# Scores of two kinds side by side in TensorE's row strips, and gelu as one function, in a gated cross-attention kernel

## The chip, the cores and the metric

The kernel runs on one core of a Trainium2 chip. The metric is the device time of one execution, in microseconds.

## The reference, cut to what matters

Four layers over x (4 lanes of 256 tokens by 128). Each layer adds a gated cross-attention (16 heads of 8, keys and values from ctx) and then a gated mixture of 8 experts.

```python
scores = jnp.einsum('bhqd,bhkd->bhqk', qh, kh) / jnp.sqrt(jnp.float32(D_K))
attn = jax.nn.softmax(scores, axis=-1)            # masks: layers 0, 1; a band of 4: layer 2; time decay: layer 3
x = x + tanh(g_xattn[l]) * out_projection(attn @ v)
# experts, top 2 of 8 (layer 3: top 1), 128 -> 512 -> 128
# layer 0: relu(h @ W1) @ W2
# layer 1: 0.5*y*(1 + tanh(0.79788*(y + 0.044715*y**3))) @ w_proj, with y = h @ w_fc + b_fc
# layer 2: (silu(h @ w1) * (h @ w3)) @ w2, 128 -> 128 -> 128, and a ninth, shared expert
# layer 3: relu(h @ W1 + b1) @ W2
x = x + tanh(g_ffn[l]) * experts(layernorm(x))
```

## The kernel before

The work is cut into 16 phases, one for each layer and lane (phase n is layer n // 4, lane n % 4). Phases are pipelined over 18 slots: in slot i the attention of phase a = i runs beside the experts of phase f = i - 2. Experts of layer 0 therefore run in slots 2 to 5, of layer 1 in slots 6 to 9, of layer 2 in slots 10 to 13, of layer 3 in slots 14 to 17. Slots 0 and 1 have no experts, slots 16 and 17 no attention. A slot is 10 steps, s = 0 to 9. The order on every engine is written out by hand: each engine runs the same two loops (slots, steps) and works off its own list strictly in that order; semaphores hold the engines together.

In a slot the attention does, for two heads at each step 0 to 7:

- first scores (max_scores, L584): query rows by keys, into PSUM smax. Each head lies in a strip of 32 partitions, so a product has 32 rows of weights. VectorE adds the mask and takes the row maximum (reduce_max, L1065), after each odd step it splits the maxima of four heads in two parts (split_max), TensorE turns them (turn_max, L604) and VectorE adds them to the queries (add_max, L1094, semaphore qm_ready).
- second scores (exp_scores, L617): a bias product (mask, band or decay) and then keys by shifted queries, into PSUM sexp, for the heads of step s - 2. ScalarE takes their exponential (exponentials, L867, semaphore exp_done), and TensorE multiplies by the values (times_v). The next second scores wait for exp_done, since sexp is one buffer.
- then the sums are copied (ScalarE, copy_sums) and turned (turn_sums), divided (VectorE, heads_out), turned again (turn_heads), copied (copy_heads, ScalarE) and projected (out_project).
- at steps 8 and 9 come the projections of the next phase: kv_project, turn, q_project, spread_k, spread_q, with copies by ScalarE (high_part, copy_turned, copy_q_stack) and VectorE between them. There too the experts' input of the phase before is turned (hbank) and its router's logits are made.

The experts: expert e is projected up one step ahead (up, L688, PSUM hbank), turned into hidden units by ScalarE (hidden_units, L900; layer 1 also uses VectorE and gelu_tanh), projected down in the step after (down, L717, PSUM ybank) and summed by VectorE (add_expert, semaphore y_acc). In layer 1 the gelu is taken apart: ScalarE makes the pre-activation and its square (L924), VectorE combines them (L1210), ScalarE takes the tanh (L936), VectorE multiplies (L1219).

In a step of a slot with experts TensorE does: first scores of s, down(s - 1), up(s + 1), a step of the sums (sum_step), turn_max after an odd step, second scores of s - 2; in layer 2 the up comes last. From slot 2 on the turned maxima go to smax, the buffer of the first scores, so that the first scores of an even step wait for qm_ready (L593).

## Time and profile before

| | us |
|---|---|
| median of 3 runs | 873.36 (869.87 to 876.31) |
| the profiled execution, its own time | 869.51 |
| its span, the part that the profile shows | 867.8 |

The profile page gives busy time by engine, the chain of work that ended last and the costliest groups. The trace behind it is read in four ways here: stretches (busy time of each engine, and the granted clock of TensorE), the timeline (one line for each run of equal instructions: start, duration from the first start to the last end, engine, line, operation, count, and in brackets how long the engine idled before and who released it), groups by line and shape, and waits. Matmuls are pipelined: they overlap, and their ends are modelled. Nearly all matmuls carry L534, a helper, so they are told apart by the tile that they write.

### The profile page before, as it was taken

What the parts mean: (1) busy time and instruction counts of PE and PEld (TensorE: products, weight loads), DVE (VectorE), ACT (ScalarE), POOL (GpSimd) and SP (SyncE); (2) the same over time, 40 slices, a digit from 0 to 9 for tenths busy, and PEclk for the clock granted to TensorE, in tenths of its full rate; (3) what the DMA queues carried; (4) which work ended last, traced back from release to release, by engine and by line L of the source; (5) the groups of instructions that cost most, each with busy time, mean ns of one, the idle gap of its engine ahead of it and who ended that gap; (6) DMA issues with size and microseconds to landing.
All of it is one profiled execution on the core that took longest, in us unless ns stands there. A gap on an engine that the chain in (4) does not pass through costs nothing.

```text
span 867.8 us, 18220 instructions
## 1 busy us (share of the span) xinstructions
PE 761.7 (88%) x6290; PEld 615.0 (71%) x6320; DVE 597.8 (69%) x2468; ACT 439.1 (51%) x898; POOL 100.7 (12%) x164
## 2 busy tenths in 40 slices
PE   3567999999999798898888988889797999999997
PEld 2343687878787676676777875667565678888987
DVE  4657566666567798895896978967787875665232
ACT  1252545344445697795886863423233354545443
POOL 4757111010000000000010000101010100000000
PEclk9976999999999999998999998967899999999999
DMA  6645001000001130000000000100000000000000
GB/s 164 194 129 147 26 2 37 14 2 2 1 2 49 49 99 2 0 2 2 2 1 2 1 2 26 50 1 2 1 1 1 2 1 2 7 3 2 7 8 7
DMA packets 22154, 22.74 MB, mean 26 GB/s; under 512 B 3104, under 2 KB 15920, under 8 KB 22064
## 3 DMA queue, kind: packets, MB, share of 16 engines
q1 hardware_dynamic: 22064, 21.57, 8.9%
q8 instruction: 53, 0.87, 0.4%
q14 instruction: 37, 0.30, 0.1%
HBM read 21.04 MB, written 0.52 MB: 25 GB/s over the span
## 4 chain that ended last, share of the span: by engine, by line
PE 61%; DVE 16%; ACT 10%; issue 8%; DMA 2%; SPq 2%; POOL 1%; ACTq 0%; DVEq 0%
PE ybank L534 18%; PE hbank L534 16%; PE smax L534 10%; PE sexp L534 9%; PE cbank L534 6%; DVE smax L1078 4%; ACT gelu_t L924 4%; ACT pre_act L924 3%; DVE hidden L1219 3%; DVE acc L1248 2%; PE cbank L662 1%; DMA up_in<-in_up_w 1%; DVE row_max L1078 1%; DVE qm_stack L1098 1%; ACT probs L877 1%
## 5 line engine op out<-in xcount | busy, mean ns | idle before, releaser
L877 ACT ACTIVATE probs<-sexp 128x1024 f32<-128x1024 f32 x96 | 99.0, 1031 | 101.1 <-PE sexp L534 98.7
L534 PE MATMUL ybank<-down_a,hidden 128*128 128x128 f32 x1024 | 129.4, 279 | 1.6 <-DVE acc L1248 1.6
L534 PEld LDWEIGHTS ybank<-down_a,hidden 128*128 128x128 f32 x1024 | 119.2, 192 | 8.2 <-issue 2.3
L534 PE MATMUL hbank<-normed_hi,up_hi 128*128 128x256 f32 x384 | 116.2, 303 | 4.8 <-ACT gelu_t L924 4.1
L1078 DVE CUSTOM_DVE_ANT_0 smax<-smax,mask 128x256 f32<-128x256 f32 x224 | 88.0, 454 | 38.5 <-PE smax L534 30.9
L534 PE MATMUL hbank<-normed_lo,up_hi 128*128 128x256 f32 x384 | 107.8, 281 | 0.0
L534 PE MATMUL hbank<-normed_hi,up_lo 128*128 128x256 f32 x384 | 107.7, 281 | 0.0
L1248 DVE SCALAR_TENSOR_TENSOR acc<-ybank,gate_use,acc 128x128 f32<-128x128 f32 x224 | 67.8, 344 | 43.8 <-PE ybank L534 43.4
L534 PEld LDWEIGHTS hbank<-normed_hi,up_hi 128*128 128x128 f32 x384 | 72.5, 189 | 12.1 <-issue 8.7
L534 PE MATMUL ybank<-down_b,hidden 128*128 128x128 f32 x512 | 66.4, 284 | 7.5 <-issue 7.1
L534 PEld LDWEIGHTS hbank<-normed_lo,up_hi 128*128 128x128 f32 x384 | 72.5, 189 | 0.0
L534 PEld LDWEIGHTS hbank<-normed_hi,up_lo 128*128 128x128 f32 x384 | 72.3, 188 | 0.0
L1078 DVE DVE_READ_ACCUMULATOR2_ANT row_max<- 128x1 f32 x512 | 71.4, 139 | 0.0
L534 PE MATMUL smax<-k_stack,q_stack 32*128 32x256 f32 x480 | 63.7, 342 | 8.5 <-DVE qm_stack L1098 3.7
L914 ACT ACTIVATE hidden<-hbank,hid_bias 128x256 f32<-128x256 f32 x128 | 50.1, 475 | 41.2 <-PE hbank L534 41.2
L534 PEld LDWEIGHTS ybank<-down_b,hidden 128*128 128x128 f32 x512 | 61.5, 197 | 12.0 <-issue 11.0
L534 PEld LDWEIGHTS sexp<-qm_stack,k_stack 32*128 32x128 f32 x512 | 40.7, 196 | 40.5 <-issue 33.1
L534 PE MATMUL sexp<-qm_stack,k_stack 32*128 32x256 f32 x512 | 68.2, 346 | 0.0
L534 PE MATMUL cbank<-probs,v_cols 128*32 128x256 f32 (+1 forms) x1024 | 67.4, 383 | 0.0
L924 ACT ACTIVATE pre_act<-hbank,hid_bias 128x256 f32<-128x256 f32 x128 | 54.2, 483 | 19.4 <-DVE hidden L1219 15.3
L1078 DVE CUSTOM_DVE_ANT_0 smax<-smax,decay 128x256 f32<-128x256 f32 x128 | 50.4, 454 | 19.1 <-PE smax L534 18.8
L413 POOL TENSOR_SCALAR attn_var_eps<-attn_mean_var 128x2 f32<-128x2 f32 x16 | 3.6, 223 | 508.7 <-DVE attn_mean_var L997 508.5
(200 smaller groups left out, 1475.3 us busy)
## 6 DMA issues: line engine op xcount, KB each, us to landing
up_in<-in_up_w SPq DMA_DIRECT2D x24, 256.0 KB, 2.7
pre_act<-in_mask SPq DMA_DIRECT2D x16, 256.0 KB, 2.8
glu_w<-in_glu_w SPq DMA_DIRECT2D x3, 512.0 KB, 5.4
x<-in_x SPq DMA_DIRECT2D x4, 128.0 KB, 2.5
ctx_t<-in_ctx_t SPq DMA_DIRECT2D x4, 128.0 KB, 2.7
out<-x SPq DMA_DIRECT2D x4, 128.0 KB, 1.8
wk<-in_wk SPq DMA_DIRECT2D x1, 256.0 KB, 3.2
wv<-in_wv SPq DMA_DIRECT2D x1, 256.0 KB, 3.6
```

Source lines behind the costliest of these rows:

```text
L413: pool.tensor_scalar(ln.var_eps[:, :], ln.mean_var[:, :, 1], EPS, None, ALU.add)\
L534: return nc.tensor.matmul(o, lhs, rhs, **kw)
L662: last = nc.tensor.transpose(cbank[:, (2 * t + g) * P:(2 * t + g + 1) * P], sums[:, u, first:first + P], ident[:, :])
L877: last = act.activation(probs[:, k % PROBS, :, :, :].rearrange("p j t n -> p (j t n)"), sexp[:, :, :].rearrange("p j n -> p (j n)"), ACT.Exp)
L914: last = act.activation(hidden[:, done % 2, 2 * u + c, :], hbank[:, u, c * S:(c + 1) * S], ACT.Relu, bias=hid_bias[3][:, e, 2 * u + c:2 * ...
L924: last = act.activation(to[:, u, c, :], hbank[:, u, c * S:(c + 1) * S], func, bias=hid_bias[1][:, e, 2 * u + c:2 * u + c + 1])
L1078: last = dve.tensor_tensor_reduce(scores, scores, bias, 1.0, -3.0e38, ALU.add, ALU.max, row_max[:, 2 * s + j, t:t + 1])
L1098: dve.tensor_tensor(qm_stack[:, g % 2, :], turn_bank(n), q_stack[:, g, :].bitcast(F32), ALU.add)\
L1219: dve.scalar_tensor_tensor(out=hidden[:, done % 2, 2 * u:2 * u + 2, :], in0=gelu_t[:, u, :, :], scalar=1.0, in1=pre_act[:, u, :, :], op0=A ...
L1248: last = dve.scalar_tensor_tensor(out=o, in0=y, scalar=g, in1=o, op0=ALU.mult, op1=ALU.add)
```

## The change

1. The second scores lag three steps behind the first in place of two. In steps 3 to 7, and in step 0 for the last two heads of the phase before, both are issued together (both_scores): the bias of the second scores, then for each half of the tokens two products of first and two of second scores. As three is odd, the four lie in four different row strips. In steps 8 and 9 second scores stand alone (heads of steps 5 and 6), at the step's start.
2. The turned maxima go to the second half of ybank in all slots, at the end of the odd step, after the step of the sums. turn_max waits for the expert sum of that step (y_acc) and down of an odd expert for qm_ready; the first scores no longer wait for qm_ready. VectorE adds the maxima at the start of the even step.
3. The steps of the sums and heads (times_v, turn_sums, turn_heads, out_project, and what ScalarE and VectorE do for them) move one step later.
4. Layer 1: ScalarE makes the hidden units with one function, Gelu_apprx_tanh, with the bias; the four operations by parts go. Exponentials come before the hidden units in even steps and behind them in odd ones (late).
5. Layer 2: up runs two experts ahead, with both halves of an expert in one bank of hbank, two banks by turns.
6. In the other layers, too, ScalarE's exponentials now stand before the hidden units of the step.

TensorE, the helpers:

```diff
-        def turn_bank(n):
-
-            return ybank[:, S:2 * S] if filling(n) else smax[:, 0, 0:S]
+        def second_scores(slot, s):
+
+            if s == 0:
+                return (slot - 1, STEPS - 1) if 1 <= slot <= PHASES else None
+            return (slot, s - 3) if slot < PHASES and s >= 3 else None
...
-                        if s % 2 == 0:
-                            pe.wait_ge(qm_ready, GROUPS * n + s // 2)
...
+                def max_scores(n, s):
+                    wait_first(n, s)
+                    for t in range(TT):
+                        for j in range(2):
+                            last = first_product(n, s, j, t)
                     last.then_inc(max_psum, 1)
...
-                    if filling(n) and GROUPS * n + g:
+                    if GROUPS * n + g:
                         pe.wait_ge(qm_ready, GROUPS * n + g)
...
+                    if not filling(n):
+                        pe.wait_ge(y_acc, experts_before(n - LAG) + 2 * g + 1)
+                    for t in range(TT):
+                        last = mm(ybank[:, S + t * P:S + (t + 1) * P], max_parts[:, t, :, :].rearrange("p h r -> p (h r)"),
...
-                    pe.wait_ge(qm_ready, GROUPS * n + s // 2 + 1)
                     if n or s:
                         pe.wait_ge(exp_done, STEPS * n + s)
                     for j in range(2):
                         score_bias(mm, sexp[:, j, :], b, layer)
...
+                def both_scores(n, s, m, i):
+
+                    exp_bias(m, i)
+                    wait_first(n, s)
+                    pe.wait_ge(qm_ready, GROUPS * m + i // 2 + 1)
+                    for t in range(TT):
+                        for j in range(2):
+                            last = first_product(n, s, j, t)
+                        if t == TT - 1:
+                            last.then_inc(max_psum, 1)
+                        for j in range(2):
+                            last = second_product(m, i, j, t)
                     last.then_inc(exp_psum, 1)
...
+                            if layer == 2 and e:
+                                pe.wait_ge(hid_ready, 2 * (done - 1))
                             else:
-                                pe.wait_ge(hid_ready, 2 * done if layer == 2 or e == 0 else 2 * (done - 1) + u + 1)
+                                pe.wait_ge(hid_ready, 2 * done if e == 0 else 2 * (done - 1) + u + 1)
...
+                            last = mm(hbank[:, done % 2, u * S:(u + 1) * S], (glu_w1, glu_w3)[u][:, e, :], fn.normed_t[:, :],
...
+                    if n + LAG < PHASES and e % 2 == 1 and e < EXPERTS:
+                        pe.wait_ge(qm_ready, GROUPS * (n + LAG) + (e + 1) // 2)
...
-                    if prev is not None and s == 0:
+                    if prev is not None and s == 1:
                         times_v(prev, GROUPS - 1)
-                    if prev is not None and s == 1:
+                    if prev is not None and s == 2:
                         turn_sums(prev, 1)
-                    if a is not None and s in (4, 6):
-                        times_v(a, s // 2 - 2)
-                    if a is not None and s == 7:
+                    if a is not None and s in (5, 7):
+                        times_v(a, (s - 5) // 2)
+                    if a is not None and s == 8:
                         turn_sums(a, 0)
```

TensorE, the loop:

```diff
+                    layer = f // LANES if f is not None else None
+                    ahead = 2 if layer == 2 else 1
                     if f is not None:
-                        up(f, 0)
+                        for e in range(ahead):
+                            up(f, e)
...
-                        elif a is not None and s < STEPS:
+                        elif first and second is not None:
+                            both_scores(a, s, *second)
+                        elif first:
                             max_scores(a, s)
+                        if second is not None and (f is None or not first):
+                            exp_scores(*second)
                         if nxt is not None and s == STEPS:
...
-                        turn_next = a is not None and s < STEPS and s % 2
-                        if turn_next and layer == 1:
-                            turn_max(a, s // 2)
-                        if more and layer != 2:
-                            up(f, s + 1)
+                        if more:
...
-                        if prev is not None and s == 2:
+                        if prev is not None and s == 3:
                             turn_heads(prev)
-                        if prev is not None and s == 3:
+                        if prev is not None and s == 4:
                             out_project(prev)
-                        if layer not in (2, None):
-                            sum_step(slot, s)
-                            if turn_next and layer != 1:
-                                turn_max(a, s // 2)
-                        if a is not None and 2 <= s < STEPS + 2:
-                            exp_scores(a, s - 2)
-                        if layer in (2, None):
-                            sum_step(slot, s)
-                            if turn_next and layer == 2:
-                                turn_max(a, s // 2)
-                            if more:
-                                up(f, s + 1)
+                        sum_step(slot, s)
+                        if f is not None and first and s % 2:
+                            turn_max(a, s // 2)
```

ScalarE, the hidden units and the loop:

```diff
-                        elif layer == 3:
+                        elif layer in (1, 3):
+                            func = ACT.Gelu_apprx_tanh if layer == 1 else ACT.Relu
                             act.wait_ge(y_psum, done - 1)
                             for c in range(2):
                                 last = act.activation(hidden[:, done % 2, 2 * u + c, :], hbank[:, u, c * S:(c + 1) * S],
-                                                      ACT.Relu, bias=hid_bias[3][:, e, 2 * u + c:2 * u + c + 1])
+                                                      func, bias=hid_bias[layer][:, e, 2 * u + c:2 * u + c + 1])
...
-                            for to, func in ((pre_act, ACT.Identity), (gelu_t, ACT.Square)):
-                                for c in range(2):
-                                    last = act.activation(to[:, u, c, :], hbank[:, u, c * S:(c + 1) * S],
-                                                          func, bias=hid_bias[1][:, e, 2 * u + c:2 * u + c + 1])
-                            last.then_inc(pre_ready, 1)
-                        elif u == 0:
-                            if done > experts_before(2 * LANES):
-                                act.wait_ge(hid_ready, 2 * done)
-                            act.activation(pre_act[:, 0, 0, :], hbank[:, 0, 0:S], ACT.Tanh, scale=0.5)\
+                        elif u == 1:
+                            act.wait_ge(hid_ready, 2 * (done - 1))
+                            act.activation(pre_act[:, done % 2, 0, :], hbank[:, done % 2, 0:S], ACT.Tanh, scale=0.5)\
                                .then_inc(glu_tanh, 1)
-
-                def gelu_tanh(n, e):
...
-                        if f is not None and f // LANES == 1 and s < EXPERTS:
-                            gelu_tanh(f, s)
+                        if a is not None and s == STEPS:
+                            copy_sums(a, 0)
                         if nxt is not None and s == STEPS:
                             copy_turned(an, nxt, smax[:, 0, :])
                             high_part(nxt, "k", k_proj, k_hi, smax[:, 1, 0:S])
                             high_part(nxt, "q", q_proj, q_hi, smax[:, 0, S:2 * S])
+                        if prev is not None and s == 3:
+                            copy_heads(prev)
                         if prev is not None and s == 2:
-                            copy_heads(prev)
-                        if prev is not None and s == 1:
                             copy_sums(prev, 1)
-                        if a is not None and s == 3 + HH // 2:
-                            copy_sums(a, 0)
-
-                        glu = f is not None and f // LANES == 2 and s <= STEPS
-                        if glu and 2 <= s and a is not None:
-                            exponentials(a, s - 2)
+                        second = second_scores(slot, s)
+                        late = f is not None and f // LANES == 1 and s % 2
+                        if second is not None and not late:
+                            exponentials(*second)
...
-                        if a is not None and 2 <= s and not glu:
-                            exponentials(a, s - 2)
+                        if second is not None and late:
+                            exponentials(*second)
```

VectorE, the loop (gelu_inner and gelu_out go; heads_out(prev, 1) and attention_sum(prev) move from steps 1 and 3 to 2 and 4; make_gates of layer 2 moves to step 1):

```diff
+                        turned = a is not None and s % 2 == 0 and 2 <= s <= STEPS
+                        if turned and f is not None:
+                            add_max(a, s // 2 - 1)
...
-                        if fl == 1 and a is not None and s < STEPS and s % 2:
-                            add_max(a, s // 2)
-                        if fl == 1 and 1 <= s < EXPERTS:
-                            gelu_out(f, s)
-                        if fl not in (1, None) and a is not None and s < STEPS and s % 2:
-                            add_max(a, s // 2)
```

## Rows read from the trace of the kernel before

**Rows 1.** Page, part 1: busy us, share of the span, instructions, by engine
```profile
PE 761.7 (88%) x6290; PEld 615.0 (71%) x6320; DVE 597.8 (69%) x2468; ACT 439.1 (51%) x898; POOL 100.7 (12%) x164
```
**Rows 2.** Windows, one slot each: PE, PEld, DVE, ACT, POOL busy, clock, DMA
```profile
97.80:146.10 48.30, 47.05 (x422) 39.12 (x425) 30.82 (x139) 21.87 (x34) 6.80 (x9) 1.00 0.04 12
...
291.20:348.60 57.40, 48.85 (x422) 39.54 (x427) 49.53 (x173) 45.12 (x100) 1.85 (x4) 1.00 0.17 47
...
520.70:565.20 44.50, 37.70 (x294) 27.88 (x297) 38.12 (x166) 18.43 (x43) 2.70 (x6) 0.92 0.13 37
...
706.70:755.70 49.00, 48.21 (x442) 42.42 (x443) 29.56 (x133) 25.27 (x51) 2.70 (x6) 1.00 0.00 1
```
**Rows 3.** Timeline of TensorE, layer 0: start us, us, operation, count, wait before
```profile
209.48 0.38 PE L534 MATMUL sexp<-qm_stack,k_stack 32*128 32x256 f32 x2
...
209.72 0.28 PE L534 MATMUL smax<-k_stack,q_stack 32*128 32x256 f32 x2
...
213.86 0.60 PE L534 MATMUL sexp<-mask,ident_b 128*128 128x512 bf16 x2
...
214.39 0.50 PE L534 MATMUL sexp<-qm_stack,k_stack 32*128 32x256 f32 x4
...
214.62 0.51 PE L534 MATMUL smax<-k_stack,q_stack 32*128 32x256 f32 x4
...
253.18 0.51 PE L534 MATMUL smax<-k_stack,q_stack 32*128 32x256 f32 x4 [0.61 <-DVE qm_stack L1098]
```
**Rows 4.** Timeline at the start of a slot, layer 0
```profile
245.77 0.43 DVE L1078 CUSTOM_DVE_ANT_0 smax<-smax,mask 128x256 f32<-128x256 f32 x1 [0.63 <-PE smax L534]
...
247.06 1.07 PE L534 MATMUL cbank<-probs,v_cols 128*32 128x256 f32 x16
...
247.27 0.17 DVE L1191 TENSOR_TENSOR pick<-iota,top_f 128x16 f32<-128x16 f32 x1
```
**Rows 5.** Timeline, step 2 of the same slot: heads turned, then copied
```profile
256.92 0.38 PE L669 MATMUL cbank<-ident,heads_tok 128*128 128x128 f32 x2
...
257.34 0.38 ACT L898 ACTIVATE heads_t<-cbank 128x256 f32<-128x256 f32 x1 [4.75 <-PE cbank L669]
```
**Rows 6.** Timeline at a slot's end, layer 0: steps 8 and 9
```profile
237.06 0.60 PE L534 MATMUL smax<-attn_normed_t,wq 128*128 128x256 f32 x2
...
237.69 0.38 ACT L844 ACTIVATE q_hi<-smax 128x256 fp32r<-128x256 f32 x1 [1.56 <-PE smax L534]
...
239.64 0.38 PE L553 MATMUL hbank<-ident,ffn_normed 128*128 128x128 f32 x2
...
240.34 0.38 ACT L849 ACTIVATE ffn_normed_t<-hbank 128x256 f32<-128x256 f32 x1
...
240.81 0.61 PE L534 MATMUL hbank<-router,ffn_normed_t 128*128 128x8 f32 x4
```
**Rows 7.** Groups by line and shape: busy us, mean ns, idle before, releasers
```profile
L877 ACT ACTIVATE probs<-sexp 128x1024 f32<-128x1024 f32 x96 | 99.0, 1031 | 101.1 <-PE sexp L534 98.7 <-issue 2.3
...
L924 ACT ACTIVATE pre_act<-hbank,hid_bias 128x256 f32<-128x256 f32 x128 | 54.2, 483 | 19.4 <-DVE hidden L1219 15.3 <-PE hbank L534 4.1
...
L936 ACT ACTIVATE gelu_t<-gelu_t 128x512 f32<-128x512 f32 x64 | 39.6, 669 | 7.7 <-DVE gelu_t L1210 7.5
...
L1227 DVE SCALAR_TENSOR_TENSOR gelu_t<-pre_act,hbank 128x256 f32<-128x256 f32 x36 | 14.9, 415 | 22.0 <-ACT pre_act L930 21.8
```
**Rows 8.** Timeline, first load of ScalarE's function table, behind the product it waits for
```profile
7.71 1.06 PE L534 MATMUL smax<-wv,ctx_t 128*128 128x128 f32 x4
...
8.88 1.28 ACT L842 ACT_TABLE_LOAD   x1 [8.88 <-PE smax L534]
```
**Rows 9.** Waits of TensorE from 20 to 98 us: total, times, longest
```profile
PE sexp L534 <- DVE qm_stack L1098: 10.9, 6, 5.2
```
**Rows 10.** Timeline of TensorE, layer 2, steps 1 and 2 of a slot
```profile
623.70 0.52 PE L534 MATMUL smax<-ident_r,max_parts 128*128 128x128 f32 x2 [3.66 <-issue]
...
625.97 0.80 PE L534 MATMUL smax<-k_stack,q_stack 32*128 32x256 f32 x4
```

More of the change, by code:

```diff
@@ L628, in exp_scores, with second_product @@
                         score_bias(mm, sexp[:, j, :], b, layer)
+                def second_product(n, s, j, t):
+                    h = 2 * s + j
+                    return mm(sexp[:, j, t * S:(t + 1) * S], k_stack[strip(h), n % 2, h // GH, t * P:(t + 1) * P],
+                              qm_stack[strip(h), h // GH % 2, :], start=False, stop=(t == TT - 1),
+                              skip_group_check=True)
+                def exp_scores(n, s):
+                    exp_bias(n, s)
+                    pe.wait_ge(qm_ready, GROUPS * n + s // 2 + 1)
                     for t in range(TT):
                         for j in range(2):
-                            h = 2 * s + j
-                            last = mm(sexp[:, j, t * S:(t + 1) * S], k_stack[strip(h), n % 2, h // GH, t * P:(t + 1) * P],
-                                      qm_stack[strip(h), h // GH % 2, :], start=False, stop=(t == TT - 1),
-                                      skip_group_check=True)
+                            last = second_product(n, s, j, t)
+                    last.then_inc(exp_psum, 1)
+                def both_scores(n, s, m, i):
[9 more added lines that the diff above has]
+                            last = second_product(m, i, j, t)
                     last.then_inc(exp_psum, 1)
@@ L769, in _ @@
                     a, f, nxt, prev = phases(slot)
+                    layer = f // LANES if f is not None else None
+                    ahead = 2 if layer == 2 else 1
                     if f is not None:
-                        up(f, 0)
+                        for e in range(ahead):
+                            up(f, e)
                     for s in range(SLOT_STEPS):
-                        layer = f // LANES if f is not None else None
-                        more = f is not None and s + 1 < experts(layer)
+                        more = f is not None and s + ahead < experts(layer)
+                        second = second_scores(slot, s)
+                        first = a is not None and s < STEPS
                         if a is not None and f is None:
@@ L1311, in _ @@
                                 split_max(a, s // 2)
[L1312 removed]
+                        if turned and f is None:
                             add_max(a, s // 2 - 1)
[L1314 to L1318 removed]
+                        if f is not None and fl != 2 and s == 0:
+                            make_gates(f)
+                        if fl == 2 and s == 1:
                             choose_experts(f)
[L1320 removed]
                             make_gates(f)
@@ L1345, in _ @@
                             mark_rows()
-                        if s == 1 and prev is not None:
+                        if s == 2 and prev is not None:
                             heads_out(prev, 1)
-                        if s == 3 and prev is not None:
+                        if s == 4 and prev is not None:
                             attention_sum(prev)
```

78 lines of the change are left out of this document (18 added, 60 removed).

## The prediction

> **What bounds the kernel now.** I read the page first: TensorE is busy 88% of the span, no other engine over 69% [rows 1]. Then I cut the span into slots, because the shares differ by layer [rows 2]. Experts of layer 0 (slots from 97.8 to 291.2 us, 48.3 us each): TensorE 47.05 busy, the rest far below; TensorE's own work sets the length. Layer 1 (291.2 to 520.7, 57.4 us on average): TensorE hardly more (48.85), but VectorE 49.53 and ScalarE 45.12: the gelu by parts adds 9 us to a slot. Layer 2 (520.7 to 706.7, 46.5 each): TensorE 37.7 and VectorE 38.12 of 44.5, each waiting for the other. Layer 3 is as layer 0. So a change of the order in TensorE's list can win in layers 0 and 3 only what TensorE idles there, and in layer 1 what the gelu adds. As every engine works its list in order, I then read the timeline at the places that the change reorders, and asked for each wait what TensorE has left to do before it.
>
> **The strips.** Two first products and two second products already run side by side where the lists put them next to each other: four of sexp from 209.48, the last of smax ends at 210.00, eight in 0.52 us; four alone take 0.51 (253.18) [rows 3]. Where the first scores wait for the turned maxima they start 0.23 late (214.39 and 214.62 to 215.13): 0.74. A slot has now six sets alone, three pairs at 0.52, two at 0.74: 6.1 us. After: four alone, six pairs: 5.2. That is -0.9 us a slot. That the new order brings the four strips together adds nothing to the pairs that are together now.
>
> **The maxima.** The wait of the step 2 scores for qm_ready, 0.61 [rows 3], goes: -0.6. But down(1) now waits for the same add_max, one product later: +0.3. Turning at the end of an odd step also waits for the expert sum of that step; in layer 0 VectorE (30.8 of 48.3 busy) is ahead there: 0.
>
> **What becomes late in a slot of layer 0 or 3.**
> - Step 0. times_v moves to step 1, so first scores of step 1 come straight behind up(1), where times_v began: 247.06. They need the first reduction, 245.77 to 247.27 [rows 4]: +0.3.
> - Step 3. ScalarE's list has copy_heads ahead of the first exponential, and the heads are turned at the step's end. From the turn to the copy 0.42, copy 0.38 [rows 5], exponential 1.03 [rows 7]: 1.75 with 0.1 of overlap. TensorE has only the rest of the turn and turn_max left, 0.55, then the bias of step 4 asks for exp_done: +1.2. Before, exp_scores and the next first scores lay after the turn and the exponential had a whole step.
> - Step 9. Exponential 5 stands behind q_hi. q_project at 237.06, q_hi ends at 238.07 [rows 6], exponential 1.03, so exp_done at 239.15. TensorE has after q_project only turn_sums, to about 238.0. exp_scores(6) is now the first thing of step 9, with spread_k, and so the next phase's keys, queued behind it: +1.2.
> - Logits. From the turn at 239.64 over two copies to the logits at 240.81 [rows 6] TensorE had second scores to do; these now stand in the next slot, and exponential 6 stands ahead of the copies: +1.0.
>
> Sum: -0.9 - 0.6 + 0.3 + 0.3 + 1.2 + 1.2 + 1.0 = +2.5 us a slot. Layer 0, four slots: +10. Layer 3: slot 14 +2.5, slot 15 (no next phase, so no q_hi) +1.3, the last two 0: +4. The bounds: from -1.5 (all waits covered) to +4 a slot.
>
> **Layer 1.** Removed: on VectorE most of the 18.7 us by which its slot exceeds that of layer 0 [rows 2], on ScalarE per expert four activations of 0.48 and two of 0.67 [rows 7]. Added per expert: four gelus. No row shows the function; the nearest is the same shape with bias, 0.48. Its bounds are 0.38 and 0.67, and in the range they give +-2. The change of functions is the open price. The trace has one load of a function table, 1.28 us, for all functions used until now, and it starts 0.1 after the product that the first activation waits for ends at 8.77 [rows 8], so a load is not hidden in the wait. Gelu is a new function; between it and exponentials there is no load (price 0) or one at each change (1.28). I take one at each change, since the trace shows that the engine works from a loaded table; with the new list there are eight changes a slot. [...]
>
> Exposed in a slot:
> - Steps 0, 1: hidden 0, exponential 7, hidden 1 are three loads (3.85), twice 1.7 and 1.03, 8.3 us, against 6.3 of TensorE's work until up(2): +2.0.
> - Step 4: before the exponential stand copy_heads, hidden 4 (1.7) and a load (1.28). The wait grows from 1.2 to 4.2: +3.0.
> - Step 6: behind up(6) ScalarE has 0.84 + 1.28 + 1.03 and 0.3 of latency, TensorE has times_v (1.07, rows 4) and a turn (0.3): +2.1.
> - Step 8: the same with hidden 7 ahead: +0.8.
>
> So a slot is 48.3 + 2.5 + 0.7 (turned gates and output bias) + 7.9 = 59.4, and about 56.4 in the two whose attention is in layer 2, where the band makes products and exponentials smaller: 231.6 in all, against 229.5: +2. What leaves ScalarE and VectorE comes back as waits of TensorE. And the clock: in layer 2 TensorE stood idle 3.66 us, and the next four products took 0.80 instead of 0.51 [rows 10]; the slot 520.7 to 565.2 was granted 0.92 of full clock [rows 2], so some 7 us of it at the lower of the two levels, 1.2 instead of 2.4 GHz, which loses up to 3.6. The wait of 4.2 is longer than 3.66, and in layer 1 TensorE is then on the path: I take +1 for each of four slots, +4 (bounds 0 and +14).
>
> **Layer 2.** With up two experts ahead VectorE no longer waits for the tanh, 22.0 us in four slots [rows 7]: -5.5 a slot at most. But each first score now stands behind a bias product (213.86 to 214.39, 0.53, rows 3), six times 3.2, and the waits of 1.2, 1.2 and 1.0 come here too: 6.6. Some of it lies in VectorE's other work. I take +0.75 a slot, +3; bounds -4 and +2 a slot.
>
> **Slots 0 and 1.** TensorE waited 10.9 us for qm_ready before second scores [rows 9]; three steps of lag take that away. But slot 0 waits for weights and VectorE has its own list: -2 (bounds -10.9 and 0).
>
> **Sum.** 10 + 4 + 2 + 4 + 3 - 2 = +21 us. On the profiled execution's 869.5 (span 867.8) that is 890.5; on the median of the runs, 873.4, which lies 3.9 above it, 894.5. I predict 892, between the two.
>
> **The rivals.**
> - Faster: layer 1 loses its 9 us. The place is the wait of step 4's bias for exp_done in layer 1. For it speaks that ScalarE needs there only some 33 us of a slot (45.1 - 37 + 15 + 10) and VectorE 30. If loads and gelus hide, a slot is 51.5 (48.5 with the band): 200, or 31 less than my 231.6, and no fall of clock, 4 more: 892 - 35 = 857. It decides against me once the average slot of layer 1 is under 53.5 us. Against it: the list has heads' copy, hidden units, load and exponential one behind another, with one sexp buffer.
> - About the same: the waits are half as long, because parts of ScalarE's and VectorE's work overlap more than single rows let me see: half of the 21, 882, which is 1% above the median.
> - No loads between gelu and exponentials: 8 x 1.28 go, of which 5.2 a slot were exposed (1.8, 1.3, 1.3, 0.8): 892 - 21 = 871. For it: nothing in the trace excludes it. Then ScalarE shows a single load.
> - The load costs twice: it waits until the engine has run empty. The one load stood behind nothing [rows 8]. If that costs another 1.28, seven of eight are exposed, 9 us a slot: 928. [...]
>
> **How the numbers follow.** Forecast 0.5, faster 0.17, half the waits 0.2, no loads 0.05, double loads 0.08. The range leaves out the last and the lower part of the second: 852 to 910, which also holds the bounds of the gelu, the clock and layer 2. About 1% is what a measurement of this kernel can tell from no change. Slower by over 1%: the forecast and the double loads, 0.58. Within: half the waits and no loads, 0.25. Faster 0.17.
>
> **What would show it.** Slots of layer 0 near 50.8 us and of layer 1 near 58 by the copies of q_stack. In step 3 heads_t directly ahead of probs on ScalarE, and TensorE's bias waiting for probs: about 1.2 in layer 0 and over 4 in layer 1. Some 33 table loads, each ahead of a gelu or an exponential. TensorE's wait for exp_done at step 9, and for ffn_normed_t before the logits. Idle time of TensorE growing by about 20 us while ScalarE's busy time falls by some 45 and VectorE's by some 75. I am wrong if the step 4 wait is absent, if layer 1 falls under 53.5 a slot, or if layer 2 gains several us a slot because VectorE and not TensorE's list sets its length.

## The result and the profile after

| | us |
|---|---|
| kernel before, median of 4 runs | 873.93 (869.87 to 876.31) |
| kernel after, median of 4 runs | 899.06 (895.03 to 900.86) |
| ratio, 95% interval | 1.029 [1.023, 1.034] |
| profiled execution after, its span | 895.03, 893.3 |

Slower by 2.9%. I had said 892, slower by over 1% with a chance of 0.58, and 852 to 910. Ratios leave out single executions that took over 1.5% longer than the fastest of their kernel, and the profiled one of the run with the choice of experts in step 0 (834.45 us) is such a one. The page, part 1, of the kernel after:

```profile
PE 757.6 (85%) x6320; PEld 613.3 (69%) x6320; DVE 526.2 (59%) x2340; ACT 395.0 (44%) x738; POOL 100.2 (11%) x164
```

Against [rows 1], VectorE lost 71.6 us of work, ScalarE 44.1, and the kernel is 25 us longer: TensorE's idle time grew from 106.1 to 135.7 us. Windows of the kernel after. The first four lines are one slot each, for the same four slots as [rows 2]; then layer 1, layer 0 and layer 2 whole, four slots each. The columns are those of rows 2; what TensorE idles in a window is its length less its busy time, and the number behind POOL is TensorE's granted clock.

```profile
98.73:149.69 50.96, 47.27 (x426) 38.54 (x429) 31.45 (x139) 21.82 (x34) 6.59 (x8) 1.00 0.04 12
302.30:363.68 61.38, 52.36 (x426) 42.47 (x426) 31.32 (x141) 35.37 (x59) 1.86 (x4) 0.92 0.16 44
540.68:587.23 46.55, 35.72 (x294) 27.33 (x296) 38.09 (x166) 17.22 (x42) 2.70 (x6) 0.93 0.12 35
726.52:778.01 51.49, 48.02 (x442) 41.84 (x442) 29.93 (x133) 25.10 (x51) 2.70 (x6) 1.00 0.01 2
...
302.30:540.68 238.38, 204.15 (x1740) 172.36 (x1740) 118.96 (x560) 137.15 (x250) 9.14 (x20) 0.93 0.04 12
98.73:302.30 203.57, 189.10 (x1692) 154.12 (x1695) 128.00 (x562) 90.75 (x145) 20.80 (x26) 1.00 0.06 17
540.68:726.52 185.84, 145.06 (x1152) 111.25 (x1154) 144.26 (x637) 60.02 (x131) 10.78 (x24) 0.93 0.03 10
```

The same three layers in the kernel before:

```profile
291.23:520.73 229.50, 197.47 (x1734) 165.00 (x1741) 191.65 (x688) 176.20 (x412) 9.08 (x20) 0.98 0.05 13
97.77:291.23 193.46, 188.50 (x1676) 156.65 (x1695) 126.27 (x563) 91.10 (x145) 20.10 (x26) 1.00 0.06 18
520.73:706.73 186.00, 161.43 (x1152) 119.35 (x1154) 145.54 (x637) 64.46 (x129) 10.79 (x24) 0.88 0.03 10
```

What the reader is to see: layer 0 is 10.1 us longer with TensorE's work as before. Layer 1 is 8.9 longer although VectorE does 72.7 less in it. Layer 2 is as long as it was, with 16.4 less of TensorE's time and 16.2 more of its idleness. The slot of layer 3 is 2.5 longer than in [rows 2].

Where TensorE waits now, of the whole span (total, times, longest):

```profile
PE sexp L533 <- ACT probs L897: 40.0, 26, 4.2
PE sexp L533 <- ACT probs L895: 15.2, 8, 3.9
PE ybank L533 <- DVE acc L1233: 14.0, 15, 2.0
PE ybank L533 <- DVE acc L1231: 12.2, 4, 3.3
```

55 us go to the exponential (probs) of the second scores before, which the next bias product has to wait for. The two places that I had named look like this in layer 0, first step 3, then step 9 with the logits:

```profile
168.97 0.38 PE L691 MATMUL cbank<-ident,heads_tok 128*128 128x128 f32 x2
...
170.82 0.59 PE L533 MATMUL sexp<-mask,ident_b 128*128 128x512 bf16 x2 [1.31 <-ACT probs L897]
...
169.38 0.39 ACT L918 ACTIVATE heads_t<-cbank 128x256 f32<-128x256 f32 x1 [4.34 <-PE cbank L691]
169.66 1.02 ACT L897 ACTIVATE probs<-sexp 128x1024 f32<-128x1024 f32 x1
...
195.73 0.59 PE L533 MATMUL sexp<-mask,ident_b 128*128 128x512 bf16 x2 [1.04 <-ACT probs L897]
...
198.86 0.61 PE L533 MATMUL hbank<-router,ffn_normed_t 128*128 128x8 f32 x4 [0.75 <-ACT ffn_normed_t L869]
```

And step 3 of layer 1, where four gelus and a table load stand between the copy of the heads and the exponential:

```profile
384.38 0.38 ACT L918 ACTIVATE heads_t<-cbank 128x256 f32<-128x256 f32 x1 [4.08 <-PE cbank L691]
384.66 1.56 ACT L935 ACTIVATE hidden<-hbank,hid_bias 128x256 f32<-128x256 f32 x4
386.24 1.28 ACT L897 ACT_TABLE_LOAD   x1
387.53 1.02 ACT L897 ACTIVATE probs<-sexp 128x1024 f32<-128x1024 f32 x1
...
388.70 0.98 PE L533 MATMUL sexp<-mask,ident_b 128*128 128x512 bf16 x2 [4.19 <-ACT probs L897]
389.62 0.58 PE L533 MATMUL smax<-k_stack,q_stack 32*128 32x256 f32 x2
...
402.77 1.01 PE L533 MATMUL sexp<-mask,ident_b 128*128 128x512 bf16 x2 [2.01 <-ACT probs L897]
```

The two bias products behind the 4.19 us of idleness took 0.98 where they take 0.59 in layer 0 (170.82 above), and the scores behind them 0.58 instead of 0.39 (at 171.35 in layer 0): here they ran at the lower of the clock's two levels. The last line is the wait of step 6 in the same slot, with the same slow bias products behind it.

### The profile page after: what moved, and what is told of

The parts are those of the page before. It is cut to its first block, busy times and chain, and to the rows that moved or that the text cites. A ratio compares the mean times of both kernels' runs of the same rounds, so it can differ in the third digit from the quotient of the medians.

```text
span 893.3 us, 17906 instructions
## 1 busy us (share of the span) xinstructions
PE 757.6 (85%) x6320; PEld 613.3 (69%) x6320; DVE 526.2 (59%) x2340; ACT 395.0 (44%) x738; POOL 100.2 (11%) x164
## 4 chain that ended last, share of the span: by engine, by line
PE 67%; DVE 11%; ACT 10%; issue 5%; SPq 3%; DMA 2%; POOL 1%; ACTq 0%; DVEq 0%; POOLq 0%
PE ybank L533 25%; PE hbank L533 16%; PE smax L533 10%; PE sexp L533 8%; PE cbank L533 5%; DVE smax L1080 4%; ACT probs L897 3%; ACT hidden L935 2%; DMA up_in<-in_up_w 1%; DMA pre_act<-in_mask 1%; ACT L935 1%; DVE acc L1233 1%; ACT L897 1%; PE cbank L684 1%; DVE row_max L1080 1%
## 5 line engine op out<-in xcount | busy, mean ns | idle before, releaser
L935 ACT ACTIVATE hidden<-hbank,hid_bias 128x256 f32<-128x256 f32 x256 | 100.4, 477 | 69.1 <-PE hbank L533 68.9
L533 PE MATMUL ybank<-down_b,hidden 128*128 128x128 f32 x512 | 76.1, 310 | 0.7 <-DVE qm_stack L1100 0.7
L533 PEld LDWEIGHTS ybank<-down_b,hidden 128*128 128x128 f32 x512 | 70.1, 220 | 5.2 <-issue 2.8
L533 PE MATMUL sexp<-mask,ident_b 128*128 128x512 bf16 x128 | 44.3, 432 | 34.1 <-ACT probs L897 34.0
L533 PEld LDWEIGHTS smax<-k_stack,q_stack 32*128 32x128 f32 x480 | 38.2, 196 | 39.8 <-issue 21.4
L929 ACT ACTIVATE hidden<-hbank 128x512 f32<-128x512 f32 x64 | 37.8, 599 | 49.3 <-PE hbank L533 46.5
```

The costliest lines, as they stand in the source:

```text
L533: return nc.tensor.matmul(o, lhs, rhs, **kw)
L929: act.activation(hidden[:, done % 2, 2 * u:2 * u + 2, :].rearrange("p c n -> p (c n)"), hbank[:, u, :], ACT.Relu).then_inc(hid_ready, 1)
L935: last = act.activation(hidden[:, done % 2, 2 * u + c, :], hbank[:, u, c * S:(c + 1) * S], func, bias=hid_bias[layer][:, e, 2 * u + c:2 * ...
```

## The experiments

All times are medians; ratios are to the kernel before in the same series (873.19 us for the first four, 869.9 for the next four, 869.97 for the last two). As the kernel before itself moved by some 3 us from series to series, a difference of a few microseconds between runs of two series says nothing, and there the ratios are the better measure.

**The copy of the heads last.** The kernel after, with one ScalarE operation moved in step 3:

```diff
-                        if prev is not None and s == 3:
-                            copy_heads(prev)
...
                             exponentials(*second)
+                        if prev is not None and s == 3:
+                            copy_heads(prev)
```

> The changed kernel with one line of ScalarE's list moved: in step 3 the copy of the turned heads stands behind the exponentials and the hidden units. My theory (TensorE waits at step 4 for the exponential that stands behind the copy): the wait goes, -1.2 us in each of the 14 slots 2 to 15, so 899 - 17 = 882, and a slot of layer 0 takes 49.7 instead of 50.9. In layer 1 it may be more, since the hidden units of expert 4 stood behind the copy too. Rival (the slots are longer because TensorE's own list is longer, the bias ahead of every pair): 899, slots unchanged.

878.43 us, 1.005 [1.002, 1.009]: 20.6 us come back from the place of a copy of 0.39 us, where I expected 17. The copy is short, but it waits for the turned heads (4.34 us of ScalarE's time at 169.38 above), and the exponential, whose input was ready, waited behind it. The layer-0 slot is 49.4 instead of 50.9; layer 0 as a whole is 5.8 us shorter, layer 1 4.9 and layer 2 2.6. The wait at step 4 of layer 0 is gone; of the 8 waits for the exponential there (9.5 us in four slots of the kernel after) the four at step 9 remain:

```profile
PE sexp L533 <- ACT probs L897: 4.3, 4, 1.1
```

**The second scores of step 9 back behind the turn.** On TensorE and on ScalarE:

```diff
-                        if second is not None and (f is None or not first):
+                        if second is not None and (f is None or not first) and s <= STEPS:
                             exp_scores(*second)
...
+                        if second is not None and s > STEPS:
+                            exp_scores(*second)
...
-                        late = f is not None and f // LANES == 1 and s % 2
+                        late = s > STEPS or f is not None and f // LANES == 1 and s % 2
```

> The changed kernel with the second scores of step 9 back where they stood, behind the spread of the keys and the turns, and their exponential behind the two copies of the turned input. My theory (1.2 us for the exponential behind q_hi, 1.0 for the logits): -2.2 us in slots 2 to 14, -1.0 in slot 15: about -29, 870; a slot of layer 0 takes 48.7. Rival (the end of a slot is a chain over the keys and queries of the next phase that takes its time in either order): 899.

878.59 us, 1.007 [1.005, 1.010]; the layer-0 slot 49.4 to 49.7. Better by 1.4 a slot and not by 2.2: with the second scores gone from there, TensorE comes to the keys' spread early and waits for the low parts of the projections. These are the two longest waits of layer 0 in this run:

```profile
PE sexp L533 <- ACT probs L899: 5.2, 4, 1.3
PE smax L533 <- DVE q_lo L1023: 2.4, 4, 0.8
```

**The table loads away.** Tanh, which the kernel uses anyway, in place of the gelu; so the output of layer 1 is not the reference's.

```diff
-                            func = ACT.Gelu_apprx_tanh if layer == 1 else ACT.Relu
+                            func = ACT.Tanh if layer == 1 else ACT.Relu
```

> The changed kernel with Tanh in place of the gelu in layer 1; the output of layer 1 is then not the reference's, the number and shapes of the instructions are the same. Tanh ran beside exponentials without a load before. My theory (loads in ScalarE's list are exposed): 32 loads go, each slot of layer 1 falls by 5 to 7 us with what the clock gives back, 899 - 24 = 875. Rival 1 (the loads are hidden, the four slots are long for their order alone): above 893. Rival 2 (the gelu itself costs more than a tanh): the hidden group's mean falls under 0.477 us.

876.62 us, 1.004 [1.001, 1.006], with one load in all. Layer 1 takes 215.52 instead of 238.38; layers 0 and 2 are within 0.7 us of what they were. The hidden units cost the same with either function (476 and 477 ns), so this is the price of the 32 loads alone, 22 us of the whole, about 5.7 a slot of layer 1. Layer 1 in this run:

```profile
307.80:523.32 215.52, 195.35 (x1740) 165.91 (x1739) 119.01 (x560) 94.59 (x218) 9.11 (x20) 0.96 0.05 14
```

Of the 22.9 us, 14.1 are idleness of TensorE and 8.8 are its own work, the same 1740 products at a granted clock of 0.96 instead of 0.93. The loads' waits by themselves are therefore 3.5 us a slot, where my terms held 5.2.

**The gelu alone.** The kernel before, every order kept, with the gelu as one function; VectorE's two operations for it go too, and up waits for the hidden units in place of the pre-activation:

```diff
-                        elif layer == 3:
+                        elif layer in (1, 3):
+                            func = ACT.Gelu_apprx_tanh if layer == 1 else ACT.Relu
...
-                        elif layer == 1:
-                            ... (Identity and Square of the pre-activation)
-                        if f is not None and f // LANES == 1 and s < EXPERTS:
-                            gelu_tanh(f, s)
```

> The kernel before with the gelu as one function alone: scores, maxima, up and all other orders stay as before, exponentials behind the hidden units in every step, so two loads a step, 64 and more. My theory (loads cost only where something waits behind them; here the exponential has a whole step until TensorE asks for it): ScalarE needs 2 x 1.28 + 1.6 + 1.03 = 5.2 us a step, so a slot of layer 1 takes 8 x 5.2 + 7 = 49 to 52 instead of 57.4, in all 874 - 26 = 848. Rival (the loads alone make the gelu as dear as the parts): 870 or more, and then the change's loss lies in the gelu.

844.14 us, 0.968 [0.964, 0.972]. With 41 loads, not the 64 and more that I had counted but more than the 33 of the kernel after, it is 29 us faster than the kernel before and 55 faster than the kernel after. So the change is two changes of opposite sign: the gelu brings 29 us, and the new order as a whole, as it was written, costs 55, 39 of them in layer 1. Layer 1 with the gelu alone:

```profile
294.71:494.23 199.52, 190.25 (x1742) 160.87 (x1742) 117.97 (x560) 147.72 (x259) 9.13 (x20) 1.00 0.05 15
```

TensorE is busy 95% of these four slots.

**Fewer loads by pairing.** The gelu alone, with the exponential ahead of the hidden units in the even steps of layer 1, so that the functions change less often:

```diff
-                        glu = f is not None and f // LANES == 2 and s <= STEPS
+                        glu = f is not None and s <= STEPS and (f // LANES == 2 or f // LANES == 1 and s % 2 == 0)
```

> The kernel before with the one-function gelu, as the run with the gelu alone (844.1 us, layer-1 slots 51.1, 51.0, 48.9 and 48.6), but in the even steps of layer 1 ScalarE does the exponential ahead of the hidden units, so that the functions change half as often. Theory: with that order the loads are already hidden behind TensorE's own work, whose content sets the layer-1 slot; halving them brings 0 to 4 us: 840 to 844, layer-1 slots 50 to 51. Rival: the loads still cost TensorE waits, some 5 a slot at 1.3 us with half of them seen: then 832 or less, slots under 49.5.

859.48 us, 0.988 [0.985, 0.992]: 15 us slower than the gelu alone (18 by the ratios), with 33 loads for 41. Neither the theory nor the rival had it slower. The wait that came:

```profile
PE hbank L533 <- ACT hidden L911: 10.7, 12, 1.8
```

In the old order TensorE makes the up product ahead of the second scores. With the exponential first, ScalarE holds back hidden units whose input has long been there, and TensorE's next up product waits for them (1.3 us in four waits with the gelu alone). The layer-1 slots went from 51.1, 51.0, 48.9 and 48.6 to 54.6, 54.5, 54.8 and 54.6, by 19.0 us in all: 11.3 are idleness of TensorE, and 7.6 are its own work, at a granted clock of 0.97 instead of 1.00.

**Both places put right.** The kernel after, with the first two edits together.

> The changed kernel with two places put right at once: in step 3 the heads are copied behind the exponential and the hidden units, and in step 9 the second scores and their exponential come behind the turn of the normed tokens and its copies. Each alone gave about 20 us (878.4 and 878.6 against 899.1). Theory: the waits lie in different steps, so they add: 858 to 860, layer-0 slots near 48.0 (51.0 less 1.5 less 1.4). Rival: one wait in TensorE's or VectorE's list stands for both (the same slack is used twice): 868 or more, layer-0 slots 49 or more.

858.57 us, 0.987 [0.983, 0.991]. The sum of the two single gains is 20.6 + 20.5, from 899.1 that is 858.0: they add. (By the ratios the sum would be 0.984, inside the interval too.) The layer-0 slot is 47.9 to 48.2, against 48.2 to 48.7 before. So what the new score order is worth there, once these two waits are gone, is about 0.3 us a slot.

**The exponential first in every step.** The same, and in layer 1 no turn by even and odd steps:

```diff
-                        late = s > STEPS or f is not None and f // LANES == 1 and s % 2
+                        late = s > STEPS
```

> As the run with both places put right, but in layer 1 ScalarE does the exponential ahead of the hidden units in every step (two table loads a step instead of about one). Theory: the length of the chain up to the exponential is what TensorE waits for in steps 4 and 6 of layer 1 (4.2 and 2.0 us a slot in the changed kernel), not the number of loads; so this is 5 to 10 us faster than that run although it loads more often, about 850. Rival: each load takes ScalarE time that ends as a wait for hidden units; twice the loads, so it is slower by 5 us or more.

829.36 us, 0.952 [0.948, 0.956], the fastest of all, with 49 loads for 33. The gain was 29 us (22.7 between the two profiled executions) where I expected 5 to 10. In the run with both places put right the waits of layer 1 for the exponential were still 19.6 us, about 3.0 and 2.0 in a slot; here they are 2.8. I had discounted them for the additional loads. What these cost is bounded: all idleness of TensorE that is left in the layer is 9.0 us. Layer 1 in the run with both places put right, then in this one:

```profile
289.91:511.48 221.57, 195.81 (x1740) 166.57 (x1741) 119.14 (x560) 137.33 (x250) 9.11 (x20) 0.96 0.05 13
```

```profile
295.03:491.39 196.36, 187.33 (x1740) 159.02 (x1739) 119.10 (x560) 157.80 (x267) 9.13 (x20) 1.00 0.05 15
```

Of the 25.2 us, 16.7 are idleness of TensorE that went, and 8.5 are TensorE's own work, the same products at a granted clock of 1.00 instead of 0.96. ScalarE now does 20 us more in less time, a chain with hardly a gap (timeline of this run):

```profile
364.10 1.28 ACT L937 ACT_TABLE_LOAD   x1
365.40 1.57 ACT L937 ACTIVATE hidden<-hbank,hid_bias 128x256 f32<-128x256 f32 x4
366.84 0.40 ACT L920 ACTIVATE heads_t<-cbank 128x256 f32<-128x256 f32 x1
367.26 1.28 ACT L899 ACT_TABLE_LOAD   x1
368.55 1.03 ACT L899 ACTIVATE probs<-sexp 128x1024 f32<-128x1024 f32 x1
369.60 1.28 ACT L937 ACT_TABLE_LOAD   x1
```

A load starts 0.01 to 0.02 us behind the end of the activation before it, and the next activation as soon behind the load. Activations without a load between them overlap by some 0.11 us (four of 0.477 take 1.57), and that is lost at a load; by these numbers a change of function takes about 1.4 us of ScalarE's time. The Trainium skill (ScalarE: Activation LUTs, What ACT_TABLE_LOAD costs) gives 1283 ns for the load, and the trace agrees. The same section of the Trainium skill adds a drain of about 1380 ns for each switch, which this trace does not show; here the measurement decides, about 1.4 a change. The same page of the Trainium skill (Table sets: the hidden batching unit) tells to batch activations by set. Two runs speak against taking that as the aim in itself: fewer loads were 15 us slower in the old order, more loads 29 us faster in the new one.

**Not interleaved.** The kernel after, the four first products ahead of the four second ones:

```diff
-                    for t in range(TT):
-                        for j in range(2):
+                    for j in range(2):
+                        for t in range(TT):
                             last = first_product(n, s, j, t)
-                        if t == TT - 1:
-                            last.then_inc(max_psum, 1)
-                        for j in range(2):
+                    last.then_inc(max_psum, 1)
+                    for t in range(TT):
+                        for j in range(2):
                             last = second_product(m, i, j, t)
```

> The changed kernel, but where first and second scores are issued together all four products of the first scores go ahead of the four of the second, head by head, instead of two of each in turn. Theory: sets that stand next to each other in the list overlap anyway, so the interleaving adds nothing: 899, within 3. Rival: the order by strips is what lets them run side by side; without it the six pairs of a slot go from about 0.52 to up to 1.04 us, 3 us a slot: 905 or more.

899.35 us against 899.06. The ratios, 1.034 and 1.029, differ by 0.5%, which lies inside their intervals; the trace is sharper, with layer 0 at 203.71 us against 203.57 and layer 1 at 238.53 against 238.38. It also shows why. One pair in layer 0:

```profile
171.25 0.39 PE L533 MATMUL smax<-k_stack,q_stack 32*128 32x256 f32 x2
171.26 0.38 PE L533 MATMUL sexp<-qm_stack,k_stack 32*128 32x256 f32 x2
171.47 0.28 PE L533 MATMUL smax<-k_stack,q_stack 32*128 32x256 f32 x2
171.48 0.28 PE L533 MATMUL sexp<-qm_stack,k_stack 32*128 32x256 f32 x2
```

The list has all four first products (smax) ahead of the second ones (sexp), yet two of each start within 0.02 us and the other two 0.22 us later: 0.51 us for eight, as in the kernel after. What ran is the same in both kernels, so the interleaving in the list is worth nothing. Whether the chip or the compiler brings the products into this order is not shown, nor what they would take if they ran one kind after the other.

**The choice of experts in step 0.** The fastest kernel, and VectorE's choice in layer 2 where it stood before:

```diff
-                        if fl == 2 and s == 1:
+                        if fl == 2 and s == 0:
                             choose_experts(f)
                             make_gates(f)
```

> The kernel with the exponential first in every step of layer 1 (829.4 us), but VectorE chooses layer 2's experts in step 0, as in the kernel before, and not in step 1. There TensorE waits 2.9 us in step 1 of each layer-2 slot, before it turns the maxima, for the expert sum that stands behind the choice on VectorE. Theory: the choice's small operations, some 2.6 us, lie on VectorE's chain wherever they stand; ahead of the second hidden units and the second reduction they delay these instead, so the wait moves and the time stays within 3 us of 829. Rival: the place alone makes the wait; moved, 2.5 us a slot come back, 10 us: 819.

831.61 us, 0.952 [0.946, 0.958], no different from 829.36 (0.952). The wait of layer 2 for the first expert sum (12.2 us in four waits) went, and this one took its place. First the row with the choice in step 1, then with it in step 0:

```profile
PE hbank L533 <- DVE hidden L1219: 2.7, 4, 0.7
```

```profile
PE hbank L533 <- DVE hidden L1219: 11.4, 8, 2.2
```

**Up one expert ahead.** The fastest kernel, with that part of the change undone in layer 2:

```diff
-                    ahead = 2 if layer == 2 else 1
+                    ahead = 1
```

> The kernel with the exponential first in every step of layer 1 (829.4 us), but in layer 2 the up products run one expert ahead instead of two; all banks alternate as with two. It prices that part of the change by itself. Theory: with one ahead VectorE waits for the tanh again and each step's down product follows its own step's chain; 1 to 3 us a slot in layer 2 (slots of 44.6, 41.3, 46.7, 47.1 become 1 to 3 longer), 833 to 841. Rivals: all of the wait that VectorE had before, 5.5 a slot, 851; or nothing, 829, since the exponential's and the sums' order sets layer 2.

828.50 us, 0.950 [0.946, 0.954]: nothing, one of the two rivals and not my theory. Layer 2 is 178.6 us against 179.7.

## Why the prediction was right, and where it was not

**The sum.** Predicted +21 us on 869.5, measured 895.03 - 869.51 = +25.5. By parts, from the lengths of the slots:

| | predicted | measured |
|---|---|---|
| layer 0, four slots | +10 | +10.1 |
| layer 1, with the clock | +6 | +8.9 |
| layer 2 | +3 | -0.2 |
| slots 0 and 1 | -2 | +0.7 |
| layer 3 and the end | +4 | +5.7 (slot 14 +2.5, behind it 115.3 - 112.1 = 3.2) |
| ahead of slot 0 | 0 | +0.2 |

**Layer 0: right in its sum and in its places, with two sizes off that cancel.** TensorE's waits over its four slots grew from 4.3 to 14.5 us, by 10.2, and the four slots grew by 10.1. After:

```profile
PE sexp L533 <- ACT probs L897: 9.5, 8, 1.3
PE hbank L533 <- ACT ffn_normed_t L869: 3.0, 4, 0.7
PE smax L533 <- DVE row_max L1080: 1.3, 4, 0.3
PE ybank L533 <- DVE qm_stack L1100: 0.7, 4, 0.2
```

Before:

```profile
PE smax L534 <- DVE qm_stack L1098: 2.4, 4, 0.6
PE sexp L534 <- issue: 1.3, 8, 0.2
PE smax L534 <- DVE q_lo L1019: 0.6, 2, 0.3
```

The six terms for waits stand in these rows: 1.2 and 1.2 for the exponential (eight waits, 9.5 us: 1.31 and 1.04), 1.0 for the logits (0.75), 0.3 for the reduction at step 0 (0.3), 0.3 for down behind qm_stack (0.2), -0.6 for the first scores' wait (2.4 in four). The runs that moved the heads' copy and the scores of step 9 gave the waits of their places back, one at a time and together, though a wait for the low parts took part of that of step 9.

The six terms add up to 3.4 us a slot, and I took 0.9 off for the strips. In the trace of the kernel before, 16 of the 1692 products of layer 0 are missing, which blurs this comparison; the run with the gelu alone has the same lists there and all products:

```profile
101.20:294.71 193.51, 190.25 (x1692) 156.67 (x1696) 126.34 (x563) 91.19 (x144) 20.13 (x26) 1.00 0.06 18
```

Against it TensorE's idleness grew by 11.2 us, 2.8 a slot and not 3.4, and its own work fell by 1.2 us, 0.3 a slot and not 0.9. The two misses are equal and cancel, so that +10 met +10.1 is in part luck.

**The strips: a mis-sized term.** I counted -0.9 a slot, and 0.3 came. With the waits of both places removed the slot is 0.3 below that of the kernel before, and layer 0 is

```profile
97.67:289.91 192.24, 187.84 (x1692) 154.10 (x1696) 128.20 (x563) 91.57 (x144) 20.77 (x26) 1.00 0.06 18
```

TensorE's own work is here 2.4 us below the 190.25 of the run with the gelu alone, 0.6 a slot, and its idleness 1.1 us above, with a wait of 0.6 a slot for the low parts. So two thirds of the term are there once the waits are gone. That the interleaving adds nothing to pairs that stand together, as I had said, holds.

**Layer 1: right in the length, wrong in how it is made up.** 238.4 against 231.6 and 4 for the clock. Of the 33 loads 32 are there, with four gelus an expert at 477 ns (I took 483 as nearest). What I summed up for ScalarE left the squares out: per expert it loses four more activations of 0.50 us (gelu_t, L924 of the kernel before, 54.8 us in all), but the 37 us a slot that I took off elsewhere hold them. The waits of TensorE in a slot, by the timeline:

- step 4: 4.2 predicted, 4.2 found; step 6: 2.1 and 2.0; step 9: 1.2 and 1.0; logits: 1.0 and 0.5.
- steps 0 and 1: 2.0 predicted, 0.3 to 0.9 found. Step 8: 0.8 predicted on top of the other waits, none found.

Two more terms were mis-sized. The loads: removing them returned 22.9 in the layer, and 20.8 of my sum were theirs, but only 14.1 of what came back is waiting. The clock: I took +1 a slot from the one wait of 3.66 in [rows 10], and the run without loads alone gave back 8.8. The same products take 204.15 us of busy time here at 0.93 and 187.33 at 1.00 in the fastest kernel. Some 1.2 of these 16.8 us are not the clock's, since in layer 0 the same two kernels differ by that much at 1.00 (189.10 and 187.86). So the lower clock costs some 15 us in the layer, nearly four times my term and just above its bound of 14. It is not all new: the kernel before has 197.47 at 0.98, where the gelu alone, in the same order, has 190.25 at 1.00. The waits at the loads and at steps 0, 1 and 8 were shorter than I summed them, which covered the miss; that the length came out so near is in part luck. The faster rival put the four slots at 200, with loads and gelus hidden, and the gelu in the old order took 199.5: its mechanism is real, but not in the lists of this change.

**Layer 2: missed by 3 us.** I took a gain of up to 5.5 a slot for up two ahead, to be eaten by the bias products and the three waits of 1.2, 1.2 and 1.0. One ahead instead of two changes nothing, so there was no such gain: the 22.0 us that VectorE waited for the tanh [rows 7] lay beside other waits. The three waits came to 6.2 us in four slots, not 13.6. What TensorE waits for here is a term that the prediction does not have: the turned maxima behind the expert sum of their step (item 2 of the change), which I set to 0 for layer 0, where VectorE is ahead. In layer 2 it is 24.1 us, the 12.2 of the last line of the whole span above and this:

```profile
PE ybank L533 <- DVE acc L1233: 11.9, 12, 2.0
```

With the other waits for VectorE it is 34.5 of 40.8 us of idleness. TensorE's busy time fell by 16 us and its idleness rose by as much, while VectorE's 145.5 became 144.3 and the length stayed; moving VectorE's choice only moved a wait. This points to VectorE's list as what sets most of layer 2, but no run shortened that list, so it stays open. It is not the whole: with both places put right, layer 2 took 182.4 us, and 179.7 with the same lists in the fastest kernel, against 185.8.

**Slots 0 and 1: the forecast gain is not there.** The 10.9 us of waiting for qm_ready [rows 9] went, as I said. In its place, from 20 to 98.7 us:

```profile
PE sexp L533 <- ACT probs L897: 10.0, 7, 2.3
```

The second scores that waited for their queries now wait for one another's exponential. I had discounted this gain for weights and VectorE, not for sexp being one buffer, which is the point on which the whole forecast otherwise rested. The measured +0.7 says little by itself: with the same lists these two slots took 77.0, 77.6 and 79.4 us in the three runs of the old order, and 77.7 to 83.1 in the kernel after and the run with Tanh.

**The rivals.** No loads (871) fell with 33 loads; the run that took them away came to 876.6. Double loads (928) fell too, since a second 1.28 is nowhere in the timeline. Half the waits (882) fell with the rows of layer 0.

## What to carry to other kernels

In a list that is worked in order, put an operation where its input becomes ready, and first whatever the next engine will ask for first: the copy of the heads, 0.39 us long, cost 20 us by waiting for its input ahead of the exponential. That order is tied to the other engine's: the exponential first, in every step, won 29 us where the second scores came first in TensorE's step, and in every other step it lost 15 where they came last. Split a combined change before judging it; here one half was worth 3.2% by itself and the other hid it. Nor was the other half bad in itself: with its waits put right, both together were worth 4.8%.

## What the runs showed of the hardware that I had not expected

- The number of table loads does not tell the time; the order around them does. With 1, 33, 33, 33, 41 and 49 loads the kernels took 876.6, 899.1, 859.5, 858.6, 844.1 and 829.4 us.
- A wait costs more than its length once the granted clock falls. From 0.96 to 1.00 in layer 1 the same 1740 products took 8.5 us less, on top of the 16.7 of idleness that went.
- The length of a wait alone does not tell whether the clock falls. In the run with both places put right, two neighbouring slots of layer 1 both had waits of 2.98 and 2.0 us; one was granted 0.94 (289.9 to 347.6 us), the other 1.00 (347.6 to 402.1).
- Four first and four second scores run side by side in 0.51 us whether the list has them two by two or four by four.
